# Setup of a two-layer kernel: loads issued from two queues, ScalarE's table loaded early, first norm in halves

**Trace summary.** One profiled execution on the slowest core, in us unless ns is written; L12 is line 12 of the kernel. 1 busy time (PEld: TensorE's weight loads), 2 busy tenths in 40 slices (PEclk: granted clock), 3 DMA queues, 4 the chain that ended last, 5 costly groups with the idle time before them and its releaser, 6 DMA issues.

```text
span 432.6 us, 7571 instructions
## 1 busy us (share of the span) xinstructions
PE 360.6 (83%) x2626; PEld 286.5 (66%) x2626; DVE 316.1 (73%) x792; ACT 238.7 (55%) x742; POOL 164.9 (38%) x137
## 2 busy tenths in 40 slices
PE   2679798989998958566886869988988999999996
PEld 1356555566677945345765757867777778888885
DVE  4489999976663467997593964568959989986564
ACT  0449797989975436245754624465645635536431
POOL 4125364545651233746548458451350040120000
PEclk9999999999999998698898998999989999999999
DMA  4911011011100300000000001204103100000001
GB/s 118 271 31 34 25 33 42 27 34 43 31 14 2 86 0 1 2 1 0 0 2 0 2 0 42 86 2 128 44 0 86 42 2 0 2 2 2 1 12 38
DMA packets 20870, 13.93 MB, mean 32 GB/s; under 512 B 2393, under 2 KB 19937, under 8 KB 20833
## 3 DMA queue, kind: packets, MB, share of 16 engines
q1 hardware_dynamic: 16016, 10.25, 8.2%
q10 hardware_dynamic: 4816, 3.21, 2.6%
HBM read 12.92 MB, written 0.52 MB: 31 GB/s over the span
## 4 chain that ended last, share of the span: by engine, by line
PE 45%; DVE 20%; issue 13%; POOL 12%; ACT 6%; DMA 1%; SPq 1%; DVEq 0%; ACTq 0%; POOLq 0%
DVE px L853 4%; PE ps L1651 4%; PE ps L1643 4%; PE ps L1328 3%; PE ps L1346 3%; PE ps L1529 3%; POOL qrT L414 3%; PE ps L1618 3%; POOL px L419 3%; PE ps L1622 3%; PE ps L1619 2%; PE ps L1623 2%; PE ps L1310 2%; POOL px L388 2%; PE ps L1292 2%
## 5 line engine op out<-in xcount | busy, mean ns | idle before, releaser
L388 POOL TENSOR_TENSOR px<-px,rec 128x1024 f32<-128x1024 f32 (+1 forms) x32 | 46.9, 1468 | 62.2 <-DVE rec L859 62.2
L746 ACT ACTIVATE oT<-ps,weight_stat 128x512 f32<-128x512 f32 x56 | 38.3, 685 | 50.9 <-PE ps L1619 50.7
L503 ACT ACTIVATE px<-px,negm 128x129 f32<-128x129 f32 (+1 forms) x128 | 56.6, 448 | 10.4 <-DVE negm L853 10.4
L1216 DVE SCALAR_TENSOR_TENSOR oT<-ps,weight_stat,oT 128x512 f32<-128x512 f32 x56 | 41.6, 748 | 22.1 <-ACT oT L746 15.8
L853 DVE CUSTOM_DVE_ANT_0 px<-ps,bias,snull 128x128 f32<-128x128 f32 (+1 forms) x128 | 45.6, 411 | 4.3 <-PE ps L1310 3.5
L419 POOL TENSOR_TENSOR px<-px,rec 128x1024 f32<-128x1024 f32 (+1 forms) x16 | 28.6, 1790 | 40.2 <-DVE rec L1047 40.2
L1346 PE MATMUL ps<-pt,v_sb 128*64 128x128 f32 x384 | 28.0, 280 | 9.2 <-DVE pt L867 6.2
L1346 PEld LDWEIGHTS ps<-pt,v_sb 128*64 128x64 f32 x384 | 20.6, 136 | 20.9 <-DVE pt L867 11.8
L867 DVE COPY pt<-ps 128x512 f32<-128x512 f32 x32 | 21.7, 677 | 14.7 <-PE ps L1328 14.7
L1489 PE MATMUL ps<-kT,qrT 128*128 128x128 f32 (+1 forms) x128 | 32.0, 373 | 0.3 <-ACT kT L648 0.3
L1328 PE MATMUL ps<-identf,px 128*128 128x128 f32 x192 | 27.5, 279 | 5.1 <-POOL px L388 5.1
(11 more groups left out here) (236 smaller groups left out, 947.1 us busy)
## 6 DMA issues: line engine op xcount, KB each, us to landing
wraw<-in_L_ffn_w SPq DMA_DIRECT2D x12, 192.0 KB, 2.7
bias<-in_fside_16xSxS ACTq DMA_DIRECT2D x7, 256.0 KB, 2.7
bias<-in_fside_16xSxS ACTq DMA_DIRECT2D x7, 128.0 KB, 2.1
k_rot<-in_L_ffn_w SPq DMA_DIRECT2D x2, 448.0 KB, 3.3
kv_sb<-in_L_ffn_w SPq DMA_DIRECT2D x2, 448.0 KB, 3.5
kv_sb<-in_L_ffn_w SPq DMA_DIRECT2D x4, 192.0 KB, 3.1
x_sb<-in_x SPq DMA_DIRECT2D x2, 256.0 KB, 3.1
wq_full<-in_L_cond_Wq SPq DMA_DIRECT2D x1, 512.0 KB, 4.9
```

Of the source, the lines that this page charges most:

```text
L388: pool.tensor_tensor(px[u][:, :, 0:W], px[u][:, :, 0:W], rec[u][:].unsqueeze(2).to_broadcast([P, 4, W]), ALU.mult).then_inc(s_norm, 1)
L503: ins = act.activation(px[u][:, k, 0:W + 1], px[u][:, k, 0:W + 1], ACT.Exp, bias=negm[u][:, k:k + 1], scale=-1.0, accum_out=sums[u][:, k:k ...
L746: act.activation(gate[n % NBUF], ps[:, 2 * (n % 2), :], ACT.Silu, scale=st[n // (2 * FG) % 2][:, 2, s:s + 1]).then_inc(ev("gate_ready"), 1)
L1216: dve.scalar_tensor_tensor(out=up[n % NBUF], in0=ps[:, 2 * (n % 2) + 1, :], scalar=st[n // (2 * FG) % 2][:, 2, FG + s:FG + s + 1], in1=gat ...
```

**Timings so far.**

| what | value |
|---|---|
| median of 3 runs | 435.61 us |
| the profiled execution, its own time | 434.31 us |
| its span in the trace | 432.6 us |
| PE busy | 360.6 us (83%) |
| DVE busy | 316.1 us (73%) |
| ACT busy | 238.7 us (55%) |
| granted TensorE clock, mean | 0.967 |
| first half of x landed, DVE starts (L798) | 3.75 us |
| 8 statistics (L798), 8 aggregates (L801) | 1.64 us, 0.63 us |
| PE's 8 transposes (L1286) start, take | 8.65 us, 2.18 us |
| wq_full: issued; issue to landing | 2.36 us; 4.9 us |
| product for the null key (L814), its sum (L817), mask rows (L822) | 1.22, 1.22, 2.25 us |

**Computes.**

```python
xn = layernorm(x, g_in)
q = (xn @ Wq).reshape(b, n, H, DH).transpose(0, 2, 1, 3) * scale
kv = xn @ Wkv
k, v = (kv[..., :DH], kv[..., DH:])
nk = jnp.broadcast_to(null_kv[0], (b, 1, DH))
nv = jnp.broadcast_to(null_kv[1], (b, 1, DH))
k = jnp.concatenate([nk, k], axis=1)
v = jnp.concatenate([nv, v], axis=1)
sim = jnp.einsum('bhid,bjd->bhij', q, k)
...
attn = jax.nn.softmax(sim, axis=-1)
out = jnp.einsum('bhij,bjd->bhid', attn, v)
```

**Patch.** SP now issues x, Wkv, Wq, two single mask rows, the weights of the second layer, and Wo last. ACT issues the gain, the null key, the first pair's bias tiles and the other small vectors, each group with its own semaphore; then it runs a one-column Exp, for which its table is loaded. The norm is made in two halves of 4 tiles: statistics and aggregates of a half, its inverse root, its 4 tiles normalised, its copy into `xnT`. The copy waits for the gain alone. The two copies of the key weights stand ahead of the normalising on DVE. The queries of every pair are multiplied with a slice of `wq_full`; `wq_p` and its 8 loads are gone.

```diff
@@ -274,26 +274,8 @@
             sp.dma_start(x_sb[:, T // 2:T, :], tiles_of_x[:, T // 2:T, :]).then_inc(ev("second_half_of_x"), 16)
             sp.dma_start(wkv_sb[:], Wkv).then_inc(s_wkv, 16)
             sp.dma_start(wq_full[:], Wq).then_inc(s_wqf, 16)
-            small = [
-                (gin_c[:], g_in.rearrange("(d o) -> d o", o=1)),
-                (gout_b[:], g_out.partition_broadcast(P)),
-                (nk_b[:], cond[0].partition_broadcast(P)),
-                (vn_b[:], cond[1].partition_broadcast(P)),
-                (vn_c[0:DH, :], cond[1].rearrange("(d o) -> d o", o=1)),
-                (vn_c[DH:P, :], cond[1].rearrange("(d o) -> d o", o=1)),
-                (nb_b[:], null_bias.partition_broadcast(P)),
-            ]
-            for dst, src in small:
-                sp.dma_start(dst, src).then_inc(s_small, 16)
-            sp.dma_start(mask_u[:], mask.partition_broadcast(P)).then_inc(s_mask, 16)
-
-            def load_pair(hp, s_in=None):
-                sp.dma_start(wq_p[:], Wq[:, bass.ts(hp, P)]).then_inc(s_wqp, 16)
-                sp.dma_start(bias_sb[1][:], bias[bass.ts(hp, 2), P:N, :].rearrange("h q k -> q h k")).then_inc(s_bias1, 16)
-                sp.dma_start(bias_sb[0][:], bias[bass.ts(hp, 2), 0:P, 0:P].rearrange("h q k -> q h k")).then_inc(s_bias0, 16)
-
-            load_pair(0)
-            sp.dma_start(wo_sb[:], Wo.rearrange("(c p) d -> p c d", p=P)).then_inc(s_wo, 16)
+            for h in range(2):
+                sp.dma_start(mask_u[DH * h:DH * h + 1], mask.partition_broadcast(1)).then_inc(s_mask, 16)
             for n, (dst, src) in enumerate([
                     (wraw[:, 0:HB, :], w_q.rearrange("(h p) d -> p h d", p=P)),
                     (wraw[:, HB:HB + KVH, :], w_k.rearrange("(h p) d -> p h d", p=P)),
@@ -305,6 +287,7 @@
                     (cs_feat[:], rope_feat),
                     (wg[:], w_gate)]):
                 sp.dma_start(dst, src).then_inc(ev("b_in"), 16)
+            sp.dma_start(wo_sb[:], Wo.rearrange("(c p) d -> p c d", p=P)).then_inc(s_wo, 16)
             sp.wait_ge(ev("w_chain"), W_PLACE[0, 3] + 1)
             half = P // 2
             sp.dma_start(sq_swap[0:half, :], q_stat[half:P, 2, 0:HB]).then_inc(ev("scales_swapped"), 16)
@@ -371,8 +354,10 @@
                 pool.wait_ge(ev(name + "_sum"), half + 1)
                 inverse_root(rstd[:, hs], ssq[:, hs], 4).then_inc(ev(name + "_root"), 1)
 
-            pool.wait_ge(s_dve0, 16)
-            inverse_root(rstd[:], mv[:, :, 1], T).then_inc(ev("rstd_ready"), 1)
+            for half in range(2):
+                hs = slice(half * 4, half * 4 + 4)
+                pool.wait_ge(s_dve0, 8 * half + 8)
+                inverse_root(rstd[:, hs], mv[:, hs, 1], 4).then_inc(ev("rstd_ready"), 1)
 
             def mask_bias(hp, i):
 
@@ -492,9 +477,24 @@
 
         @block.scalar
         def _(act):
-            act.wait_ge(s_pe0, 8)
-            act.wait_ge(s_small, 16 * 7)
-            act.activation(xnT[:], ps[:, 0:2, :].rearrange("p b c -> p (b c)"), ACT.Copy, scale=gin_c[:, 0:1]).then_inc(s_act0, 1)
+            act.dma_start(gin_c[:], g_in.rearrange("(d o) -> d o", o=1)).then_inc(ev("gain_in"), 16)
+            act.dma_start(nk_b[:], cond[0].partition_broadcast(P)).then_inc(ev("null_key_in"), 16)
+            for i in (1, 0):
+                act.dma_start(bias_sb[i][:], bias[0:2, i * P:(i + 1) * P, 0:(i + 1) * P].rearrange("h q k -> q h k")).then_inc(
+                    s_bias1 if i else s_bias0, 16)
+            for dst, src in ((nb_b[:], null_bias.partition_broadcast(P)),
+                             (vn_b[:], cond[1].partition_broadcast(P)),
+                             (vn_c[0:DH, :], cond[1].rearrange("(d o) -> d o", o=1)),
+                             (vn_c[DH:P, :], cond[1].rearrange("(d o) -> d o", o=1)),
+                             (gout_b[:], g_out.partition_broadcast(P))):
+                act.dma_start(dst, src).then_inc(s_small, 16)
+            act.wait_ge(s_ident, 1)
+            act.activation(warm[:], identf[:, 0:1], ACT.Exp)
+            act.wait_ge(ev("gain_in"), 16)
+            for half in range(2):
+                act.wait_ge(s_pe0, 4 * half + 4)
+                act.activation(xnT[:, half * HALF:(half + 1) * HALF], ps[:, half, :], ACT.Copy,
+                               scale=gin_c[:, 0:1]).then_inc(s_act0, 1)
 
             def exps(hp, u):
                 i, bh, W = unit(u)
@@ -526,10 +526,6 @@
                 if hp:
                     act.wait_ge(s_scored, hp * 4 - 1 + half)
                 act.activation(qT[:, half * HALF:(half + 1) * HALF], ps[:, 7, :], ACT.Copy).then_inc(s_qev, 1)
-
-            def load_queries(hp):
-
-                act.dma_start(wq_p[:], Wq[:, bass.ts(hp, P)]).then_inc(s_wqp, 16)
 
             def load_bias(hp, i):
 
@@ -567,8 +563,6 @@
                         load_bias(hp, 0)
                     if last:
                         continue
-                    if u == 1:
-                        load_queries(hp + 1)
                     if u == 2:
                         load_bias(hp + 1, 1)
                     if u == 3:
@@ -791,31 +785,32 @@
                 n0[0] += 1
                 ins.then_inc(s_dve0, 1)
 
-            dve.wait_ge(s_x, 16)
-            for t in range(T):
-                if t == T // 2:
+            for half in range(2):
+                if half:
                     dve.wait_ge(ev("second_half_of_x"), 16)
-                m0(dve.bn_stats(stats[:, t, :], x_sb[:, t, :]))
-            for t in range(T):
-                dve.wait_ge(s_dve0, t + 1)
-                m0(dve.bn_aggr(mv[:, t, :], stats[:, t, :]))
-
-            dve.wait_ge(ev("rstd_ready"), 1)
-            for t in range(T):
-                m0(dve.tensor_scalar(xh[:, t, :], x_sb[:, t, :], mv[:, t, 0:1], rstd[:, t:t + 1], ALU.subtract, ALU.mult))
-
-            dve.wait_ge(s_small, 16 * 7)
-            dve.wait_ge(s_wqf, 16)
+                else:
+                    dve.wait_ge(s_x, 16)
+                for t in range(half * 4, half * 4 + 4):
+                    m0(dve.bn_stats(stats[:, t, :], x_sb[:, t, :]))
+                for t in range(half * 4, half * 4 + 4):
+                    dve.wait_ge(s_dve0, half * 4 + t + 1)
+                    m0(dve.bn_aggr(mv[:, t, :], stats[:, t, :]))
             dve.wait_ge(s_wkv, 16)
             m0(dve.tensor_copy(wkk[:, 0:DH], wkv_sb[:, 0:DH]))
             m0(dve.tensor_copy(wkk[:, DH:P], wkv_sb[:, 0:DH]))
-
+            for half in range(2):
+                dve.wait_ge(ev("rstd_ready"), half + 1)
+                for t in range(half * 4, half * 4 + 4):
+                    m0(dve.tensor_scalar(xh[:, t, :], x_sb[:, t, :], mv[:, t, 0:1], rstd[:, t:t + 1], ALU.subtract, ALU.mult))
+
+            dve.wait_ge(ev("null_key_in"), 16)
+            dve.wait_ge(s_wqf, 16)
             prod = oT[:, 0, :]
             m0(dve.tensor_tensor(prod.rearrange("p (h c) -> p h c", h=HA), wq_full[:].rearrange("p (h c) -> p h c", h=HA),
                                  nk_b[:].unsqueeze(1).to_broadcast([P, HA, DH]), ALU.mult))
             dve.wait_ge(s_dve0, 27)
             m0(dve.tensor_reduce(u_sb[:], prod.rearrange("p (h c) -> p h c", h=HA), AX.X, ALU.add))
-            dve.wait_ge(s_mask, 16)
+            dve.wait_ge(s_mask, 32)
             dve.wait_ge(ev("mask_zeroed"), 2)
             for h in range(2):
                 r = slice(DH * h, DH * h + 1)
@@ -823,7 +818,7 @@
 
             dve.wait_ge(s_pe0, 11)
 
-            dve.wait_ge(s_small, 16 * 7)
+            dve.wait_ge(s_small, 16 * 5)
             m0(dve.scalar_tensor_tensor(out=snull[:], in0=ps[:, 6, 0:T * HA].rearrange("p (t h) -> p t h", h=HA),
                                         scalar=-float(DH) ** -0.5, in1=nb_b[:].unsqueeze(1).to_broadcast([P, T, HA]),
                                         op0=ALU.mult, op1=ALU.subtract))
@@ -1282,14 +1277,15 @@
         def _(pe):
             pe.wait_ge(s_ident, 2)
             for t in range(T):
-                pe.wait_ge(s_dve0, 17 + t)
+                pe.wait_ge(s_dve0, 19 + t)
                 pe.transpose(ps[:, t // 4, (t % 4) * P:(t % 4) * P + P], xh[:, t, :], identf[:]).then_inc(s_pe0, 1)
 
             def queries(hp, half):
-                pe.wait_ge(s_wqp, hp * 16 + 16)
+                if hp == 0:
+                    pe.wait_ge(s_wqf, 16)
                 if not (hp == 0 and half == 0):
                     pe.wait_ge(s_qev, hp * 2 + half)
-                pe.matmul(ps[:, 7, :], wq_p[:], xnT[:, half * HALF:(half + 1) * HALF], start=True, stop=True).then_inc(s_q, 1)
+                pe.matmul(ps[:, 7, :], wq_full[:, hp * P:(hp + 1) * P], xnT[:, half * HALF:(half + 1) * HALF], start=True, stop=True).then_inc(s_q, 1)
 
             def scores(hp, u):
                 i, bh, W = unit(u)
@@ -1393,6 +1389,8 @@
             queries(0, 0)
             pe.wait_ge(s_dve0, 26)
             for half in range(2):
+                if half:
+                    pe.wait_ge(s_act0, 2)
```

(6 more changed lines are left out.)

**Estimate beforehand.** The prediction took a serial start as the bound, with PE's first product at 14.56 us and the rest following in fixed order. It summed 435.6 - 5.2 (earlier start) - 0.6 = 429.8 us, range 427.6 to 432.2.

**Outcome.** Change in run time: -0.82%.

The kernel after the change takes 431.73 us (median of 10 runs, 430.57 to 434.12), the kernel before 435.45 us (10 runs, 434.15 to 436.25). The ratio is 0.9918, 95% interval 0.9903 to 0.9934: faster by 3.7 us, or 0.8%. The profiled execution after took 431.16 us, with a span of 429.4 us (before: 434.31 and 432.6).

A forecast was written before the change was run, and what follows sets the result against it.

The forecast's parts named there:

- The wait that ends last in the setup: Setup: a small vector landing 6.11 us after issue at 5.93 holds ACT's 1.28 us table load and copy; PE starts at 14.56.
- The first product at 9.3 us: Setup on PE: with vector wait and table load gone, queries start near 9.3 us, 5.2 us earlier than 14.56.
- The condition set on wq_full: Setup loads: the 9.3 us start holds only if wq_full, landed at 7.3 us before, arrives by then beside the other queue's loads.
- the other side: Slower case: x and wq_full land some 3 us late, later work meets 4 us more waits, 437.3 us; chance of slower 0.02.
- the sum over the norm: Norm in setup: statistics, roots and normalising by halves end near 9.0 instead of 10.3 us, transposes near 9.3.
- Products from the first to the first pair, 7.35 us less up to 1: PE before the first pair: same products take 7.35 us, pair near 16.6; slow time under transposes saves up to 1 us more.
- The lead reaches the end: Rest of the kernel: little later waits for loads, so the 5.2 us lead was expected to last to the end.
- The seven loads taken off ACT: ACT: seven query-weight loads that it no longer issues were claimed to be worth some tenths of a us.

**Why the prediction was right or wrong.**

The prediction was 429.8 us, range 427.6 to 432.2. Measured were 431.73 us, within the range but 3.7 us below the kernel before instead of the 5.8 forecast. That the range held is in part luck. The setup gave 2.16 us by the traces; from 435.45 us that alone makes 433.3, above the range. Another 1.6 us came from where the prediction had no step and no run shows a cause.

**The main cause of the gain.** Two loads that landed late and stood on the path one behind the other are no longer waited for. One is the last of seven small vectors, which landed at 12.04 us and held ACT's table load and first copy; the other is the second copy of the first pair's query weights, which landed at about 13.8 us. With only these waits and the table load taken out of the kernel before, on one queue and with one norm of 8 tiles, it took 431.72 us, the same as the whole change (ratios 0.9931 and 0.9918 with overlapping intervals), and the first pair of heads started at 19.85 us (21.84 before, 19.68 with the change).

**The wait that ends last in the setup.** The prediction named the small vector alone, and gave the query weights that are no longer loaded "some tenths" for freeing ACT. This reading of the profile was incomplete. With the vectors' wait and the table load gone but the second copy of the weights kept, the first pair started at 21.05 us, a lead of 0.8 us; multiplying from the whole matrix brought the next 1.2 us. In the profile of before the second load hid behind the first: it landed before PE had anything to multiply, so no wait was charged to it. Its issue in the timeline of the kernel before, and its row among the DMA issues (KB, us to landing), gave it away, 7.03 us plus 6.8:

```profile
7.03 0.43 SPq L291 DMA_DIRECT2D wq_p<-in_L_cond_Wq  x1
```

```profile
wq_p<-in_L_cond_Wq SPq DMA_DIRECT2D x1, 64.0 KB, 6.8
```

The measured times don't divide the same way. With the small vectors' wait alone gone the kernel took 433.30 us, and 433.53 with the early table load added: 1.9 to 2.2 us of gain where the first pair gained 0.4 to 0.8. The step to 431.72 us is some 1.5 us, and the intervals of the two ratios overlap (0.9936 to 0.9969 and 0.9903 to 0.9959). So the part of each load is shown at the first pair, by one trace of each kernel, and by the times only the part of both together. The table load was no cost by itself: once ACT waited only for the gain, it ran at 7.39 us beside the norm.

**The first product at 9.3 us.** This is the step that failed: it started at 12.04 us. The sum took the landing of x from the kernel before, where DVE read all 8 tiles by 5.39 us. With the change the second half of x landed at 7.36 us, 6.08 us after its issue, and DVE idled 1.96 us for it. The condition set on wq_full, landed by 9.3 us, failed too: issued at 2.36 us, it landed 8.3 us later, at 10.7, which would have held the first product until then. Delayed loads stood only in the sentence on the other side, put down to bias tiles and later weights. The cause is the second queue: with every load back on one queue, and halves, early table and whole matrix kept, the second half of x landed at 4.4 us and wq_full at 7.4, the first product started at 9.40 us and the kernel took 428.98 us. So the sum over the norm was right (x's first half landed 0.2 us earlier there than before), and its assumption about the loads was wrong.

Either kind of load on the second queue is enough. The gain and the null key alone (32.5 KB in 256 short rows) put the second half at 6.45 us and the first product at 11.41; the bias tiles alone (384 KB) put them at 5.9 and 11.09 us. The kernels took 430.59 and 430.73 us. In these two and in the change the DMA engines carried 88 to 124 GB/s from 2 to 3 us, against 244 with all loads on one queue; why is not shown.

The Trainium skill's page "DMA: Bandwidth & Descriptors", section "Why small descriptors are slow (HBM only)", names a fixed overhead of each packet or operation whatever its size. By the packets' own time it is too small to be the cause here. With the two small loads alone on the second queue, this is that queue's row for 1.5 to 6.5 us (packets, MB, their time as a share of 16 engines):

```profile
q10 hardware_dynamic: 288, 0.03, 4.3%
```

All its packets took 4.3% of 5 us, 0.2 us on each engine, and x's second half was 2 us late; and the lull was as deep beside the tiles' longer rows. The same page, section "Queues, rings and completion order", has a DMA engine take turns between queues packet by packet. By that, loads on another queue needn't wait behind x as they do in its own queue, and the landing times here agree: with the gain on the second queue it landed at 4.0 us, ahead of x's second half at 7.36; no run shows the turns themselves.

**Products from the first to the first pair, 7.35 us less up to 1.** They took 7.64 us (12.04 to 19.68), against 7.28 before by the same view: 0.36 us longer instead of up to 1 us shorter. The prediction saw rightly that PE is slow at first: two passes of 512 columns took 1.71 us at 12.25 and 0.86 at 17.20 us, half the rate, as 1.2 is to 2.4 GHz, while the granted clock reads 1.00 throughout. But in the change the earlier start didn't shorten the slow part. Over the runs these products took 6.73 to 7.95 us, and nearly all of the difference lies in the key products among them (2.34 to 3.39 us on the chains of waits); what sets that was not found.

**The lead reaches the end.** It did: PE's mask products led by 2.1 to 2.2 us from the first to the last, 108 us later. The seven loads taken off ACT, which were to be worth some tenths, thus show nothing: they lie within this stretch, and the lead is the same at both ends. After the first attention the lead changed by -0.5 and +1.6 us, where the granted clock dipped in one execution and not, or less, in the other. That the change moves the dips systematically was not shown; a single execution can't tell.

The medians differ by 3.7 us, so some 1.5 us is not explained by the setup. Within the change's own runs the slowest, 434.12 us, has the lowest mean clock, 0.955. But the mean clock doesn't account for the excess: at a mean of 0.963 runs of the kernel after took 431.69 to 432.19 us and runs of the kernel before 435.35 to 436.21. The excess isn't this change's alone: each of the other kernels gained more, by its median against that of the kernel before run beside it, than its first pair did, from 0.4 us (bias tiles alone on the second queue) to 2.2 us (two small loads alone). Where in the span a dip falls matters (the one near 315 us cost 1.6 us, a longer one near 160 us 0.5), and the one trace of the kernel before is of a quick execution, so its first pair may not be typical; neither was tested, and the cause stays open.

**The other side.** 437.3 us needed late loads and new waits further on (its terms, 429.8 + 3 + 4, add up to 436.8). The loads came as late as it said: x's second half at 7.36 us against 4.4 with one queue, wq_full at 10.7 against 7.3 before. No new wait followed further on.

**What to carry to other kernels.**

When a late load leaves the critical path, look up when every other input of the next instruction lands, also those that no wait is charged to: the second one is hidden by the first. Here the first pair of heads gained 0.4 to 0.8 us until the second load was off the path too, and 2.0 us then. Before loads are spread over a second queue, ask what the first queue's order was protecting: here the first load on the path was delayed by loads that nobody needed yet, by short rows as much as by large tiles, and one queue in the order of use was 2.75 us faster (428.98 against 431.73). An operation divided in halves helps only if its input arrives in halves as early: with the late loads off the path the kernel took 431.72 us with one norm and one queue, 431.73 with halves and two queues, and 428.98 with halves and one queue.

**What the runs showed of the hardware.**

- Two small loads, 128 rows of 4 bytes and 128 of 256 bytes, on a second queue delayed the landing of a 256 KB load by 2 us (6.45 against 4.4), though their own packets took 0.2 us on each engine. Two loads of 384 KB in all delayed it by 1.5 us (5.9).
- The time to issue a load isn't fixed. ACT's issue of one small vector took 1.64 us in the change, and 0.43 us on SP's queue in the kernel before. Two queues aren't needed for it: with one queue, in the kernel before, SP's issue of one weight load of the second layer took 4.60 us (at 10.34 us).
- GpSimd and VectorE disturb each other in the setup. Since the bias tiles land earlier, POOL adds the causal mask to them (L368) while DVE still normalises. This is DVE's line L804 in the kernel after (duration ns min/median/max):

```profile
L804 DVE TENSOR_SCALAR xh<-x_sb,mv,rstd x8: 336/340/783, 8.6 to 10.9; 128x128 f32<-128x128 f32 x8
```

The tile of 783 ns started at 10.93 us and POOL's add at 10.96; it stands on the chain of waits and costs 0.44 us over the median. The product for the null key behind it took 1.71 us instead of 1.22. It did so where it overlapped POOL's adds (the change and the kernel with all loads on one queue), and took 1.21 us in the two kernels where the adds had ended before it started. The Trainium skill, page "SBUF — State Buffer", section "SBUF: two separate sides", has the two engines share one pair of ports. A VectorE instruction in a two-port mode, or one with two SBUF inputs beside a GpSimd instruction that reads SBUF, can be shut out by GpSimd or shut it out, and whoever starts first holds the pair for the whole instruction. The longer product agrees with that. The tile of 783 ns agrees less well, as by the trace it started 0.03 us ahead of the add; starts on POOL are rough, and the lock itself is not in the trace.
